# 32-head attention of a two-layer transformer kernel: turned scores, exponential and products one step later

**Trace summary.** One profiled execution on the slowest core, in us unless ns is written; L12 is line 12 of the kernel. 1 busy time (PEld: TensorE's weight loads), 2 busy tenths in 40 slices (PEclk: granted clock), 3 DMA queues, 4 the chain that ended last, 5 costly groups with the idle time before them and its releaser, 6 DMA issues.

```text
span 2845.8 us, 71711 instructions
## 1 busy us (share of the span) xinstructions
PE 2411.3 (85%) x22617; PEld 1826.0 (64%) x22617; DVE 2205.9 (78%) x5896; ACT 1649.8 (58%) x5029; POOL 1524.3 (54%) x1932
## 2 busy tenths in 40 slices
PE   3698888888888988979889798898888888888987
PEld 2466666676666856657566676666666676666856
DVE  7786787868787686877878678786787868787686
ACT  3783547736486364853658446684457835477364
POOL 2683338824486244852459434683347823487244
PEclk6899989999999999999999999999999999999999
DMA  6100100001000110001000010000100001000100
GB/s 245 60 5 9 50 5 14 5 16 42 5 14 5 31 28 13 6 9 31 24 17 5 5 37 19 17 5 5 48 7 17 5 12 46 5 14 5 31 28 9
DMA packets 60843, 68.08 MB, mean 24 GB/s; under 512 B 6505, under 2 KB 53226, under 8 KB 60043
## 3 DMA queue, kind: packets, MB, share of 16 engines
q1 hardware_dynamic: 60430, 63.07, 7.2%
HBM read 46.20 MB, written 16.85 MB: 22 GB/s over the span
## 4 chain that ended last, share of the span: by engine, by line
PE 41%; DVE 24%; issue 15%; ACT 8%; POOL 8%; DVEq 1%; POOLq 0%; ACTq 0%
PE banks L742 11%; PE banks L744 10%; PE banks L743 10%; ACT arena L1151 3%; DVE small L1518 3%; POOL arena L1313 3%; POOL arena L1297 2%; DVE arena L1414 2%; DVE arena L1401 2%; PE banks L999 2%; DVE arena L1412 2%; DVE arena L1446 2%; ACT arena L1168 1%; DVE hf L1390 1%; PE banks L756 1%
## 5 line engine op out<-in xcount | busy, mean ns | idle before, releaser
L1355 POOL TENSOR_TENSOR farena<-farena 128x256 f16<-128x256 f32 x352 | 240.0, 685 | 517.6 <-ACT farena L1242 517.6
L1346 POOL TENSOR_TENSOR arena<-arena 128x1024 f16<-128x1024 f32 x128 | 273.7, 2138 | 308.7 <-ACT arena L1184 308.6
L742 PE MATMUL banks<-hth,whi 128*128 128x256 f16 x1536 | 430.0, 280 | 0.1
L743 PE MATMUL banks<-htl,whi 128*128 128x256 f16 x1536 | 430.0, 280 | 0.0
L744 PE MATMUL banks<-hth,wlo 128*128 128x256 f16 x1536 | 429.3, 279 | 0.0
L1297 POOL TENSOR_SCALAR arena<-arena,small 128x128 f32<-128x128 f32 (+1 forms) x516 | 389.9, 767 | 72.2 <-DVE small L1441 72.2
L1233 ACT ACTIVATE farena<-banks 128x256 f32<-128x256 f32 x352 | 134.6, 383 | 373.0 <-PE banks L744 318.8
L1168 ACT ACTIVATE arena<-arena,small 128x128 f32<-128x128 f32 (+1 forms) x516 | 286.3, 583 | 0.0
L1177 ACT ACTIVATE arena<-banks 128x1536 f32<-128x1536 f32 x128 | 185.6, 1450 | 168.3 <-PE banks L1007 167.9
L1313 POOL TENSOR_TENSOR arena<-arena 128x384 f32<-128x384 f32 x262 | 272.1, 1038 | 19.9 <-DVE arena L1414 19.5
L742 PE MATMUL banks<-whi,hth 128*128 128x512 f16 (+2 forms) x652 | 224.8, 351 | 29.4 <-PEq L593 29.4
(11 more groups left out here) (225 smaller groups left out, 7998.3 us busy)
## 6 DMA issues: line engine op xcount, KB each, us to landing
arena<-in_wall_dram SPq DMA_DIRECT2D x16, 730.0 KB, 6.3
gate<-gates_dram SPq DMA_DIRECT2D x32, 256.0 KB, 3.4
stacks<-vl SPq DMA_DIRECT2D x48, 128.0 KB, 3.1
qst<-stacks SPq DMA_DIRECT2D x128, 48.0 KB
kst<-stacks SPq DMA_DIRECT2D x128, 48.0 KB
xin<-in_x_dram SPq DMA_DIRECT2D x18, 256.0 KB, 2.7
stacks<-q1h SPq DMA_DIRECT2D x32, 128.0 KB, 2.4
out_dram<-xs SPq DMA_DIRECT2D x16, 256.0 KB, 2.7
```

The source lines that it names most:

```text
L742: nc.tensor.matmul(dst, lhs[0], rhs[0], start=start, stop=False, skip_group_check=skip)
L743: nc.tensor.matmul(dst, lhs[0], rhs[1], start=False, stop=False, skip_group_check=skip)
L1346: nc.gpsimd.tensor_tensor(p1l[:, y, 0:1024], p1[:, y, 0:1024], p1h[:, y, 0:1024], ALU.subtract).then_inc(lo_pool.handle, 1)
L1355: nc.gpsimd.tensor_tensor(fl[:, z, :], fa[:, (n - 1) % 3, :], fh[:, z, :], ALU.subtract)\
```

**Starting point.**

| quantity | value |
|---|---|
| median of three runs | 2846.38 us (2840.21 to 2851.3) |
| the profiled execution | 2848.65 us, span 2845.8 us |
| TensorE busy | 2411.3 us, 85% |
| VectorE busy | 2205.9 us, 78% |
| ScalarE busy | 1649.8 us, 58% |
| GpSimd busy | 1524.3 us, 54% |
| one exponential of the stage (L1177), 128 of them | 1450 ns |
| one subtraction on GpSimd (L1346), 128 of them | 2138 ns |

**Computes.**

```python
def _L1_attn_ref(hidden_states, W_attn, b_attn, W_proj, b_proj):
    ...
    scores = jnp.einsum('bhqd,bhkd->bhqk', q, k) / jnp.sqrt(jnp.float32(D))
    scores = jnp.where(causal, scores, jnp.float32(MASKED_BIAS))
    alibi = jnp.where(causal, (cols - rows).astype(scores.dtype), 0.0)
    scores = scores + alibi * m
    probs = jax.nn.softmax(scores, axis=-1)
    attn = jnp.einsum('bhqk,bhkd->bhqd', probs, v)
    ...
h = _layernorm(x, axis=-1) * (1 + ca) + sa
x = x + ga * _L1_attn_ref(h, ...)
h = _layernorm(x, axis=-1) * (1 + cb) + sb
x = x + gb * _L1_ffn_ref(h, ...)
```

**Change tried.** Turned scores and the exponential move from group u-1 to group u-2 in step u, the rounding and its remainders from u-2 to u-3, and the products from u-3 to u-4. The stage has 19 steps instead of 18, and the items from `at` on come a step later in it. On VectorE `max1` now comes before the held items. The products of group w wait until the maxima of group w+3 were read from the shared bank. `HELD` is still made from the items behind steps under 16.

```diff
--- before.py
+++ after.py
@@ -77,9 +77,7 @@
              8: [("rt3", 1)], 10: [("ct", 1)], 16: [("resf", 0, 0), ("lna", 2, 0)], 17: [("lnb", 2, 0)],
              18: [("lnc", 2, 0), ("lnd", 2, 0)], 20: [("q1", 0)], 21: [("k1", 0)], 23: [("v1", 0)],
              28: [("at1", 0)], 30: [("resf", 0, 1)]}
-AFTER_AT1 = {1: [("lna", 2, 1), ("lnb", 2, 1)], 2: [("lnc", 2, 1), ("lnd", 2, 1)], 3: [("q1", 1)], 4: [("k1", 1)], 6: [("v1", 1)],
-             11: [("at", 0)], 12: [("pj", 0), ("lna", 3, 0)],
-             13: [("lnb", 3, 0)], 14: [("lnc", 3, 0), ("lnd", 3, 0)], 16: [("ff1", 0)], 17: [("ff1", 1)]}
+AFTER_AT1 = {1: [("lna", 2, 1), ("lnb", 2, 1)], 2: [("lnc", 2, 1), ("lnd", 2, 1)], 3: [("q1", 1)], 4: [("k1", 1)], 6: [("v1", 1)], 12: [("at", 0)], 13: [("pj", 0), ("lna", 3, 0)], 14: [("lnb", 3, 0)], 15: [("lnc", 3, 0), ("lnd", 3, 0)], 17: [("ff1", 0)], 18: [("ff1", 1)]}
 AFTER_FF1 = {2: [("at", 1)], 3: [("pj", 1), ("lna", 3, 1)], 4: [("lnb", 3, 1)], 5: [("lnc", 3, 1), ("lnd", 3, 1)],
              7: [("mc", 0), ("lna", 0, 0)], 8: [("lnb", 0, 0)],
              9: [("lnc", 0, 0), ("lnd", 0, 0)], 10: [("resf", 1, 0)], 18: [("resf", 1, 1)]}
@@ -93,7 +91,7 @@
     ORDER += [("at0", _u)] + AFTER_AT0.get(_u, [])
 for _v in range(2, 2 * J0 + 3):
     ORDER += [("ff0", _v)] + AFTER_FF0.get(_v, [])
-for _w in range(1, 19):
+for _w in range(1, 20):
     ORDER += [("at1", _w)] + AFTER_AT1.get(_w, [])
 for _v in range(2, 2 * J1 + 3):
     ORDER += [("ff1", _v)] + AFTER_FF1.get(_v, []) + AHEAD.get(_v, [])
@@ -1016,6 +1014,8 @@
                     wait(lo_dve, w + 1)
                     if r == 0:
                         wait(misc_free, MISC[("v1", s)])
+                    if w + 3 < W1G:
+                        wait(qm_ready, w + 4)
                     if w % 2 == 0:
                         wait(pv_read, w // 2)
                     for j in range(4):
@@ -1034,10 +1034,10 @@
                         turn_max(u - 1)
                     if u < W1G:
                         seen_second(u)
-                    if 0 <= u - 1 < W1G:
-                        turned_scores(u - 1)
-                    if 0 <= u - 3:
-                        attend1(u - 3)
+                    if 0 <= u - 2 < W1G:
+                        turned_scores(u - 2)
+                    if 0 <= u - 4:
+                        attend1(u - 4)
 
                 def stage(item):
                     kind = item[0]
@@ -1242,10 +1242,10 @@
                             nc.scalar.activation(fh[:, z, :], fa[:, (n - 1) % 3, :], ACT.Copy).then_inc(hid_hi.handle, 1)
                     elif kind == "at1":
                         u = item[1]
+                        if 0 <= u - 3 < W1G:
+                            p1_hi(u - 3)
                         if 0 <= u - 2 < W1G:
-                            p1_hi(u - 2)
-                        if 0 <= u - 1 < W1G:
-                            exps1(u - 1)
+                            exps1(u - 2)
                     elif kind == "lnc":
                         k, s = item[1:]
                         wait(misc_free, MISC[item])
@@ -1338,7 +1338,7 @@
                     elif kind == "first":
                         norms_and_rope(U0)
                     elif kind == "at1":
-                        w = item[1] - 2
+                        w = item[1] - 3
                         if 0 <= w < W1G:
                             y = w % 2
                             wait(pv_mm, w - 1)
@@ -1552,15 +1552,15 @@
                 def at1(u):
                     if 0 <= u - 1 < W1G:
                         add_max(u - 1)
-                    if u >= 5 and u % 2:
-                        attended((u - 5) // 2)
+                    if u >= 6 and u % 2 == 0:
+                        attended((u - 6) // 2)
+                    if u < W1G:
+                        max1(u)
                     for item in HELD.get(u, []):
                         stage(item)
-                    if u < W1G:
-                        max1(u)
-                    if 0 <= u - 2 < W1G:
-                        p1_lo(u - 2)
-                    if u == W1G + 2:
+                    if 0 <= u - 3 < W1G:
+                        p1_lo(u - 3)
+                    if u == W1G + 3:
                         attended(W1G // 2 - 1)
 
                 over = lambda k: rt_m[:, k, :].unsqueeze(2).to_broadcast([P, TT, EXPERTS])
```

**Outcome.** Run time went up by 2.6%.

The changed kernel takes 2926.05 us as the median of four runs (2910.61 to 2934.76), the kernel before 2843.3 us beside it. The ratio is 1.0264, with a 95% interval of 1.024 to 1.0288: 2.6% slower, where 0.7% faster was forecast. By the medians alone it is 2.9%. The profiled execution took 2910.61 us.

A forecast was written before the change was run, and what follows sets the result against it. VectorE was taken to bound most steps of the 32-head stage. Gains of 1.3 and 2.8 us less costs of 1.2 and 0.4 gave 2.5 us an iteration, 20 us in eight: 2826 us, range 2804 to 2850.

The forecast's parts named there:

- the reordering on VectorE: In the 32-head stage, reductions of the scores run before held items; claimed as what can shorten the stage.
- Splits free their bank: Splits of held items in the 32-head stage free their bank about 1.8 us later; cost 0.4 us an iteration.
- 0.43 us of idle time to be filled: VectorE's idle time before 1355.24 us, at the second normalisation; with 0.85 us before 1348.11, a gain of 1.3 us.
- The two normalisations: Two-instruction pairs on VectorE, 2.59 and 2.54 us; behind the reductions mostly miss GpSimd's subtraction, gaining 2.8 us an iteration.
- The turned scores a step later: In the 32-head stage, shortens only TensorE's wait for the shifted queries, which it mostly has time for.
- the last round: One more TensorE round of turned scores and products before the feed-forward; takes 2.0 us, of which 1.2 us stay.
- The way to the other side: Normalisations still meet GpSimd's subtraction, the last round costs 2.0 us, later splits 0.8: 2868 us; slower by over 0.5%: 0.11.

**Why the prediction was wrong.**

The kernel was forecast at 2826 us and took 2926.05. The main cause is the new order on VectorE: the reductions of the scores run ahead of held items (pieces of other work that VectorE takes inside a step of the stage) that TensorE waits for. With the order alone put back, the kernel took 2822.98 us, 103 us less (3.4% by the ratios to the kernel before), and 0.77% less than the kernel before (ratio 0.9923, 0.9899 to 0.9946).

**VectorE has no operation more, and what can shorten the stage is the reordering on VectorE.** This is the step of the prediction that failed. It took VectorE's list as the bound and asked only what each place does for VectorE's own idle time. The held items are short but they are what the next entry of TensorE's list waits for: the remainder of the turned rows feeds the query projection, the splits of the queries and of the turned attention free the bank of the key projection and of the output projection, the split of the keys starts the stores and loads of the stacks. Behind 1.9 us of reductions and the split of the maxima (two small instructions that write them in two float16 parts, 0.4 to 2 us) they come late, TensorE stops, and the turn of the next maxima stands behind the stopped projection in TensorE's list, so that VectorE stops after it. In the changed kernel TensorE waits 25.4 us for the remainder, 24.4 for splits and 21.8 for loads, and VectorE waits 62.1 us for turned maxima; with the order put back these are 2.2, none, none and 13.4 us. TensorE also ran at a lower clock with the stops: the same matmuls kept it busy for 2418.8 us at a granted clock of 0.946, and for 2393.6 us at 0.956 with the order put back. No run separates this share from the waits.

**Splits free their bank about 1.8 us later, which I put at 0.4 us an iteration.** The delay was seen and priced as if TensorE had slack at that place. The steps without held items do have it: from the start of the 7th exponential of an iteration to that of the 12th it takes 18.48 us in the changed kernel and 18.49 with the order put back. What waits for a split does not: from the 3rd to the 4th, where the key projection waits for the bank, it takes 6.14 against 4.72 us, and from the 6th to the 7th, where scores wait for the loads, 7.71 against 3.90. Put ahead of the reductions again, the four splits alone gave back 70 us, 9 us an iteration; the key split by itself, through the loads behind it, gave 36 us by the medians and 30 by the ratios. The remainder of the turned rows was not in the sum as a cost at all, only as 0.43 us of idle time to be filled; alone behind the reductions it costs 38 us.

**The two normalisations take 2.6 and 2.5 us beside GpSimd's subtraction; behind the reductions they miss it, 1.4 us back for each.** They did fall, to 0.73 and 0.74 us, more than was forecast, and the kernel gained nothing from it through the order. Two things were missing. First, the step later alone has the same effect: with VectorE's old order they take 0.73 and 0.74 us as well, since GpSimd's subtraction moved by a step. Second, where the order does it, on the kernel before, GpSimd's subtraction meets the split of the maxima instead: the normalised rows were busy for 29 us less (75.4 to 46.3), the first instruction of that split for 31.8 us more (53.9 to 85.7), and VectorE's busy time went from 2205.9 to 2210.4 us. The Trainium skill, SBUF — State Buffer, section Who interferes with whom, states that the port pair which VectorE shares with GpSimd is an exclusive lock, and that `tensor_scalar`, the operation of the normalised rows, can take it in its two-port modes. The trace of the kernel before agrees: two of them took 2.59 us from 1348.11 us, where GpSimd's subtraction started at the same time and took 2.13 us, and one takes 0.40 us at the shortest.

**The turned scores a step later shorten only a wait that TensorE has time for, and the last round costs 1.2 us net.** Too low in the total. The step later alone is worth 23 us, 2.8 us an iteration: from 342.22 to 339.38 us. From the start of an iteration's first exponential to that of its sixteenth it takes 67.11 us instead of 74.07, and 4 us come back behind them, 272.21 instead of 268.22 us, where the first exponential comes a step later and a last round has to be made up; the runs do not part these two.

**The way to the other side.** It was given as 2868 us: the normalisations still collide, the last round costs in full, the splits cost 0.8 us an iteration. The first did not happen in the changed kernel, though VectorE gained nothing all the same (2205.9 to 2229.8 us of busy time). What the last round costs by itself no run shows. The splits cost about ten times their 0.8 us, 70 us in eight iterations. The right direction stood in the text with one of the right items, at a tenth of its price.

The parts do not add. On the kernel before, the order alone made 2887.07 us, 41 us more; on the kernel with the step later it makes 103 us more. Two readings have the size for some 56 of these 62 us, and no run tests them: the three waits of TensorE are 44.9 us with the order alone and 71.6 with both, and the shorter normalised rows, 29 us of busy time, are given by either part and counted once. The busy time of the split of the maxima does not tell the two cases apart: the order adds 31.8 us to its first instruction in either (53.9 to 85.7, and 45.8 to 77.6). The rest stays open.

**What to carry to other kernels.**

Before moving an item down an engine's list, ask what the other engines' lists have waiting for it, not whether its own engine has idle time: a 0.7 us operation that a projection, a bank or a transfer waits for belongs ahead of 1.9 us of reductions; here the remainder alone, 0.7 us long, cost 38 us behind them. A pipeline made one step deeper and a new order inside the step are two changes; made apart here, one gave 0.8% and the other took 1.4%, or 3.4% on top of the first. Where one engine stops in its list, look at what stands behind the stopped entry: here the stop of 2 us came back as a second stop on the engine that had caused it. And when an operation is moved out of the way of another engine's, look at what takes its place there: with the order alone the collision with GpSimd only passed from the normalised rows to the split of the maxima.

**What the runs showed of the hardware.**

VectorE's split of the maxima, 128 x 8 elements, takes about 0.2 us by itself and up to 2.05 us beside GpSimd's subtraction. Minimum, median, maximum in ns, from the changed kernel:

```profile
L1528 DVE SCALAR_TENSOR_TENSOR mcols<-small,mcols x128: 194/195/2047, 312.8 to 2839.8; 128x8 f16<-128x8 f32 x128
```

and the two instructions as they run together:

```profile
1430.25 4.20 POOL L1346 TENSOR_TENSOR arena<-arena 128x1024 f16<-128x1024 f32 x2
...
1432.46 2.05 DVE L1528 SCALAR_TENSOR_TENSOR mcols<-small,mcols 128x8 f16<-128x8 f32 x1
```

It ends at 1434.51 us, and GpSimd's subtraction, two of them from 1430.25 us for 4.20 us, at 1434.45. L1525, the other instruction of the split, has the same shape and did the same: 1.76 us from 1373.92 us, beside a subtraction of 2.12 us from 1373.52. The Trainium skill, SBUF — State Buffer, section Who interferes with whom, states that a VectorE instruction with two inputs in SBUF contends with a GpSimd instruction that reads SBUF, that the pair of ports which they share is an exclusive lock, and that the order of issue decides who blocks. The trace agrees: GpSimd's instruction started first in both cases, and VectorE's, which takes 0.2 us by itself, ended within 0.1 us of it. In all, L1525 was busy for 53.9 us before, 85.7 with the order alone, 45.8 with the step later alone and 77.6 in the changed kernel, so it is the order that pushed this instruction, which the turn waits for, under GpSimd's subtraction for longer. The 2.05 us of L1528 belong to the step later: its maximum is 2044 ns with the order put back as well, and 196 ns in the kernel before.
